# A transformer block in fp32: the head's modulation in quarter pieces, FFN weights loaded later, FFN banks preset with x2 over the gate

## Chip, cores and metric

One core of a Trainium2 chip. The metric is device time in microseconds. Abbreviations of the profile: PE is TensorE (PEld its weight loads), DVE VectorE, ACT ScalarE, POOL GpSimd, SP SyncE; a "q" behind a name is that engine's sequencer. A granted clock of 1.00 is TensorE's 2.4 GHz level.

## What is computed

Two batches of 512 tokens, 512 channels. `_attn` reads compressive memory instead of scores; only every fourth query head is used, and the four copies of a head share one result, so the kernel sums Wo over the four.

```python
mod = (silu(c) @ wmod).reshape(2, 6, 1, -1)
sa, ca, ga, sb, cb, gb = (mod[:, i] for i in range(6))
ga = (2*(ga >= 0) - 1) * maximum(abs(ga), 0.25)      # gb likewise
h = layernorm(x) * (1 + ca) + sa
x = x + ga * attn(h)
h = layernorm(x) * (1 + cb) + sb
x = x + gb * ffn(h)
# attn: sig_q = elu(h Wq' + bq) + 1; num = sig_q M; den = sig_q z + eps; (num / den) repeated 4x, times Wo'
# ffn:  x W' + b  +  2 * lora, where a softmax router over 15 entries weighs 8 experts of rank 16:
#       logits = x router' + rb; w = top-8 probabilities gathered by expert_map
#       lora = ((x A') * w) B'
```

## The kernel before

Everything is fp32, split for TensorE into a rounded part and the rest ("hi" and "lo"): a product is hi*hi, hi*lo and lo*hi. Tokens lie in 8 tiles of 128 (4 a batch). Each engine runs a hand-written order; semaphores join them.

**Transfers.** Nearly all DMAs are issued by SP, in program order; a wait on SP holds all that stands behind it. `ring` has three slots of 1 MB, filled in the order of `ITEMS` (line 54): two halves of sa/ca (mod0, mod1, each 256 columns of both), Wq in halves of four heads (wq0, wq1), the other mods, the FFN weights fw0 and fw1, the denominators' rows rb0 and rb1. `released` (218) waits until a slot's former item has been used. Wo's four copies are added up in `wosum` by DMAs of POOL with accumulation (`wo_add`, 361), in two halves a; each waits for the one before in its half.

**Head.** VectorE takes statistics of x's tiles 0 to 3 (617), POOL takes the inverse root (`rstd`, 312, a power), VectorE normalizes (`apply`, 621), TensorE transposes (`ln1_transpose`, 902). For the modulation TensorE makes rows (`mod_rows`, 875, four products in four row groups), ScalarE copies them (`mod_evac`, 415), TensorE transposes (`mod_transpose`, 890), VectorE sums the four groups (`mod_finish`, 649). Then ScalarE applies it per chunk k of 128 channels: once as the rounded part in `HT` (433 called from 541), once in full (`ln1_chunk`, 435; for two of the four chunks VectorE does it, `ln1_full`, 633), and VectorE takes the rest (`ln1_lo`, 641). POOL casts Wq per head (`wq_hi`, `wq_lo`, 328 to 341).

**Units.** `query` (924) makes one head of one batch, a unit, with 12 products of 512 columns; 16 units u. Units alternate between two banks; ScalarE and VectorE turn a unit into `sig` (475, 477, 670). Behind certain units stand the other mods (`MOD_STEPS`), the gates (`gate_cols`, `gate_transpose`, `gate_row`; the gates' rows are sent through DRAM and come back on all partitions as `gates`), LN1 of batch 1, the denominators and, behind units 13 to 15, `fold` (976), which multiplies M with `wosum`.

**Steps.** Then 8 steps s, one per tile: `project` (990, attention output), LN2 of tile s-1, `ffn` of tile s-2 (1013), `lora` of tile s-3. VectorE in step s: `attn_out` (778, x2 = x + gate * result), statistics, `route_max` and `route_weights` of tile s-2 (789, 794), `ffn_out` of tile s-3 (818). Each FFN tile has two banks of 328 columns, preset by ScalarE with the bias (`bias_init`, 511). `ffn_out` multiplies by gate b into `et`, POOL adds x2 (`residual`, 393), SP sends the tile out; for tile 7 VectorE does the addition (836). POOL casts the FFN weights after unit 15 (376 to 392), ahead of its part of the steps.

Of the kernel before, what the change touches and what calls it, by code (L numbers as in the profile page):

```python
# [54 lines left out]
LB_AT = 3 * HID  # L55


def build(nc, x_d, c_d, wmod_d, wq_d, bq_d, z_d, wo_d, m_d, fw_d, lb_d, fb_d, map_d, out_d):
    with ExitStack() as ctx:
        dscr = nc.dram_tensor("dscr", (HEADS, S), F32, kind="Internal").ap()  # L60
        gscr = nc.dram_tensor("gscr", (2, B * KC, P), F32, kind="Internal").ap()
# [29 lines left out]
        gates = sb("gates", [P, 2, B, HID])  # L91
        mrow = sb("mrow", [P, HID])
        rden_hi = sb("rden_hi", [P, TPB, 4, 2], F32R)
        et = sb("et", [P, 2, S])
        fbias = sb("fbias", [P, FW])
# [4 lines left out]
        ce = sb("ce", [P, 3, KC, B])  # L100
        zin = sb("zin", [P, HEADS])
        bqs = sb("bqs", [P, 3, HEADS])
        mods = sb("mods", [P, 4, KC, B])
        gcol = sb("gcol", [P, 3, B, KC])
# [49 lines left out]
        def mod_bank(i):  # L154
            return (ps_den if i == 1 else ps_mod)[:, :]

        def mod_row(i):
            return (rfull if i == 1 else mrow)[:, :]
# [4 lines left out]

        def ffn_et(t):

            return 0 if t == TILES - 2 else 1
# [19 lines left out]
        wq_first = sem("wq_first")  # L186
# [14 lines left out]
        fg_ready, res_ready, res_last, out_in = sem("fg_ready"), sem("res_ready"), sem("res_last"), sem("out_in")  # L201
        block = ctx.enter_context(nc.Block())

        item = {name: i for i, name in enumerate(ITEMS)}

# [5 lines left out]
        def landed(eng, name):  # L211

            eng.wait_ge(ring_in[item[name] % RING], 16 * (item[name] // RING + 1))
# [3 lines left out]
        def _(sp):  # L217
            def released(name):

                i = int(name[-1])  # L220
                if name.startswith("mod"):
                    sp.wait_ge(mod_done, i + 1)
                elif name.startswith("wq"):
                    sp.wait_ge(wqh_ready, 4 * i + 4)
                    sp.wait_ge(wql_ready, 4 * i + 4)
# [34 lines left out]
            load("wq1")  # L260
# [5 lines left out]
            for name in ITEMS[5:10]:  # L266
                load(name)
            sp.dma_start(lb_raw, lb_d).then_inc(lb_in, 16)

            def gate_rows(g):  # L270

                sp.wait_ge(grow_ready, g + 1)
                sp.dma_start(gscr[g], grow[0:B * KC, g, :]).then_inc(gate_out[g], 16)
# [896 lines left out]
```

## Time and profile before

| | us |
|---|---|
| median of 3 runs | 177.25 (176.45 to 177.35) |
| profiled execution | 174.94 |
| its span, first to last record | 173.1 |
| TensorE busy | 163.2 (94%) |
| VectorE, ScalarE, POOL busy | 103.1, 78.3, 77.2 |
| mean granted clock of TensorE | 0.992 |

The span of the trace lies 1.8 us under the same execution's time; the profiled execution itself lies 2.3 under the median of the other runs. A busy TensorE here means that products follow each other without a gap.

### The profile page before, as it was taken

To read this page: it belongs to the slowest core of one execution; us is meant where nothing else is said; L and a number is where in the kernel's file an instruction comes from. 1 tells how busy PE (TensorE), PEld (TensorE's weight loads), DVE (VectorE), ACT (ScalarE), POOL (GpSimd) and SP (SyncE) were. 2 spreads that over 40 slices of the span, in tenths; PEclk is the share of its full clock that TensorE was granted. 3 is DMA by queue.
4 is the path that set the end of the run, shared out by engine and by line. 5 is a ranking of instruction groups with operands and counts; after the bars stand their busy time and mean duration, and the time that the engine had idled before them with its cause. 6 is when DMAs were issued, how large, how long until landed. Compare 5 with 4: busy or idle time off the path is not lost.

```text
span 173.1 us, 2419 instructions
## 1 busy us (share of the span) xinstructions
PE 163.2 (94%) x842; PEld 125.3 (72%) x842; DVE 103.1 (60%) x256; ACT 78.3 (45%) x165; POOL 77.2 (45%) x99
## 2 busy tenths in 40 slices
PE   6978989899999999999999999999999999999990
PEld 2344548688556876466668898898988989899980
DVE  4824772534574376655615798776764646656683
ACT  3025565419944445656311781552543507257410
POOL 2444879800111156254993269997220312202132
PEclk9999999999999999999999999999999999999996
DMA  4999999999999999322000930000101010100104
GB/s 129 361 366 412 423 410 422 418 308 212 216 232 261 219 260 235 94 97 94 28 4 8 346 142 0 0 0 0 64 19 43 0 61 4 62 0 0 61 4 182
DMA packets 7372, 26.82 MB, mean 155 GB/s; under 512 B 1576, under 2 KB 1848, under 8 KB 5184
## 3 DMA queue, kind: packets, MB, share of 16 engines
q1 hardware_dynamic: 6352, 20.37, 31.0%
q0 software_dynamic: 864, 6.29, 17.6%
q8 instruction: 7, 0.11, 0.3%
q14 instruction: 5, 0.04, 0.1%
q10 hardware_dynamic: 144, 0.00, 0.0%
HBM read 24.52 MB, written 2.14 MB: 154 GB/s over the span
## 4 chain that ended last, share of the span: by engine, by line
PE 78%; DMA 8%; POOL 5%; DVE 4%; issue 1%; SPq 1%; ACT 1%; DVEq 0%; ACTq 0%
PE bank L1008 25%; PE bank L936 19%; PE bank L1026 5%; PE bank L1024 5%; PE bank L1025 5%; PE bank L987 4%; DMA ring<-wq_dram 4%; DMA ring<-wmod_dram 4%; POOL WQ L341 3%; PE bank L886 3%; PE bank L1045 3%; PE bank L950 2%; PE bank L921 2%; POOL WQ L334 1%; PE bank L910 1%
## 5 line engine op out<-in xcount | busy, mean ns | idle before, releaser
L936 PE MATMUL bank<-HT,WQ 128*128 128x512 f32 x192 | 48.9, 402 | 2.3 <-ACT HT L433 1.4
L936 PEld LDWEIGHTS bank<-HT,WQ 128*128 128x128 f32 x192 | 34.7, 188 | 15.2 <-issue 3.9
L433 ACT ACTIVATE bank<-bank,mods 128x128 f32<-128x128 f32 (+1 forms) x38 | 16.3, 478 | 21.3 <-PE bank L921 21.3
L1008 PE MATMUL bank<-MW_hi,ql 128*128 128x512 f32 x64 | 25.0, 391 | 0.0
L670 DVE SCALAR_TENSOR_TENSOR sig<-bank,bqs,et 128x512 f32<-128x512 f32 x16 | 12.0, 750 | 20.3 <-ACT et L477 20.3
L475 ACT ACTIVATE et<-bank,bqs 128x512 f32<-128x512 f32 x16 | 11.0, 684 | 25.9 <-PE bank L936 25.9
L1024 PE MATMUL bank<-WQ,HT 128*128 128x328 f32 x64 | 21.2, 331 | 0.0
L1026 PE MATMUL bank<-WQ,HT 128*128 128x328 f32 x64 | 20.0, 313 | 0.0
L315 POOL TENSOR_SCALAR rs<-mv 128x1 f32<-128x1 f32 (+2 forms) x11 | 2.6, 239 | 32.2 <-DVE mv L619 31.9
L395 POOL TENSOR_TENSOR x_sb<-et,x_sb 128x512 f32<-128x512 f32 x7 | 9.1, 1293 | 15.8 <-DVE et L833 15.7
L364 POOL DMA_DIRECT2D wosum<-wo_dram x6 | 5.8, 1033 | 22.9 <-DMA wosum<-wo_dram 22.9
L784 DVE TENSOR_TENSOR et<-bank,gates 128x512 f32<-128x512 f32 x8 | 5.5, 691 | 16.7 <-PE bank L1008 16.7
L1025 PE MATMUL bank<-HT 128*128 128x328 f32 x48 | 15.0, 312 | 0.0
L1008 PEld LDWEIGHTS bank<-MW_hi,ql 128*128 128x128 f32 x64 | 12.0, 188 | 2.6
L451 ACT ACTIVATE hn<-x_sb,rs 128x512 f32<-128x512 f32 x8 | 6.5, 814 | 15.0 <-POOL rs L322 15.0
L1008 PE MATMUL bank<-MW_hi,HT 128*128 128x512 f32 x32 | 13.1, 409 | 0.0
L1008 PE MATMUL bank<-MW_hi,WQ 128*128 128x512 f32 x32 | 12.6, 393 | 0.0
L631 DVE TENSOR_TENSOR HT<-bank,HT 128x512 fp32r<-128x512 f32 x16 | 10.8, 688 | 2.8 <-ACT HT L444 2.2
L1008 PE MATMUL bank<-MW_lo,HT 128*128 128x512 f32 x32 | 12.5, 390 | 0.0
L1008 PE MATMUL bank<-MW_lo,WQ 128*128 128x512 f32 x32 | 12.5, 390 | 0.0
L1024 PEld LDWEIGHTS bank<-WQ,HT 128*128 128x128 f32 x64 | 12.1, 189 | 0.0
L1026 PEld LDWEIGHTS bank<-WQ,HT 128*128 128x128 f32 x64 | 12.0, 188 | 0.0
(133 smaller groups left out, 316.1 us busy)
## 6 DMA issues: line engine op xcount, KB each, us to landing
ring<-wmod_dram SPq DMA_DIRECT2D x6, 1024.0 KB, 9.8
wosum<-wo_dram POOLq DMA_DIRECT2D x6, 1024.0 KB, 11.4
x_sb<-x_dram SPq DMA_DIRECT2D x8, 256.0 KB, 6.9
wosum<-wo_dram SPq DMA_DIRECT2D x2, 1024.0 KB, 10.7
ring<-rscr SPq DMA_DIRECT2D x2, 1024.0 KB, 5.6
out_dram<-x_sb SPq DMA_DIRECT2D x7, 256.0 KB, 2.0
ring<-fw_dram SPq DMA_DIRECT2D x2, 655.0 KB, 15.8
ring<-wq_dram SPq DMA_DIRECT2D x2, 512.0 KB, 9.3
```

Source lines behind the costliest of these rows:

```text
L395: pool.tensor_tensor(x_sb[:, t, :], et[:, ffn_et(t), :], x_sb[:, t, :], ALU.add).then_inc(res_ready, 1)
L433: return act.activation(dst, src, ACT.Identity, bias=shift, scale=scale)
L451: act.activation(ln_tile(TILES + t), x_sb[:, t, :], ACT.Identity, bias=rs[:, 1, 2, t:t + 1], scale=rs[:, 1, 1, t:t + 1]).then_inc(hn_ready, 1)
L475: act.activation(et[:, u % 2, :], ps_main[u % 2][:, :], ACT.Relu, bias=bqs[:, 2, h:h + 1], scale=-1.0).then_inc(neg_ready, 1)
L631: dve.tensor_tensor(dst[1], full, dst[0].bitcast(F32), ALU.subtract).then_inc(lo_ready, 1)
L670: dve.scalar_tensor_tensor(out=sig[b][:, h, :], in0=ps_main[u % 2][:, :], scalar=bqs[:, 1, h:h + 1], in1=et[:, u % 2, :], op0=ALU.add, op1 ...
L936: ins = pe.matmul(ps_main[u % 2][:, :], WQ[:, w, h, k, :], HT[:, b, half, k, :], start=(half == 0 and k == 0 and w == 0), stop=(half == 1 ...
L987: pe.matmul(ps_fold[h][:, :], mT[:, h, :], wosum[:, h, :], start=True, stop=True).then_inc(mw_done, 1)
L1008: ins = pe.matmul(ps_main[t % 2][:, :], lhs, MW[w][:, h, :], start=(h == 0 and a == 0 and w == 0), stop=(h == HEADS - 1 and a == 1))
L1024: pe.matmul(dst, h2[:, t % 2, 0, k, :], fhi[:, k, cols], start=False, stop=False, skip_group_check=True)
L1025: pe.matmul(dst, h2[:, t % 2, 0, k, :], flo(k)[:, cols], start=False, stop=False, skip_group_check=True)
L1026: ins = pe.matmul(dst, h2[:, t % 2, 1, k, :], fhi[:, k, cols], start=False, stop=(k == KC - 1), skip_group_check=True)
```

## The change

**Head in quarters.** sa and ca come in four pieces of 512 KB (128 channels of both), the first halves of two heads' Wq in two parts of 256 KB (two chunks of both heads each), interleaved; cin is issued by ScalarE's queue. A piece has rows of 256 columns in the front half of a bank and its transposes in the back half, alternating ps_mod and ps_den. VectorE now makes the copy of the rows (`piece_evac`, adding a tile `plus` of zeros and ones) and the sum (`piece_finish`). Units 0 and 1 run chunk by chunk. ScalarE makes the full form of chunks 1 to 3, VectorE of chunk 0. The sigmoid's division goes to POOL (a power), as do two small sums of bq. Unit 2 gets ps_den; units from 3 on swap banks, and so do the projections. POOL takes the power of tiles 4 to 7 behind head 5's casts instead of behind all. Order of wq1 and mod2 is swapped; mod2's rows come behind unit 2 instead of unit 1, its transposes behind unit 4; gate 0's columns are taken in front of sig 5 instead of sig 4.

**FFN weights.** SP waits for `wo_in[2][1]`, the landing of the last addition but two, before it issues fw0.

**FFN presets.** For tiles 4 to 7 (batch 1) POOL makes x2 / gate + bias in the ring's slots of rb0 and rb1, from a third row with 1/gate that comes with the second gate; ScalarE presets the banks with it; VectorE multiplies by the gate straight into x_sb, with no residual addition, and SP waits for VectorE. Tiles 0 to 3 stay as they were.

```diff
-MOD_STEPS = {2: 2, 8: 3, 10: 4, 13: 5}
+MOD_STEPS = {3: 2, 8: 3, 10: 4, 13: 5}
-ITEMS = ["mod0", "mod1", "wq0", "mod2", "wq1", "mod3", "mod4", "mod5", "fw0", "fw1", "rb0", "rb1"]
+ITEMS = ["mod0", "mod1", "wq0", "wq1", "mod2", "mod3", "mod4", "mod5", "fw0", "fw1", "rb0", "rb1"]
+        def q_bank(u):
+            return ps_den if u == 2 else ps_main[u if u < 2 else (u - 1) % 2]
+        def piece_bank(j):
+            return [ps_mod, ps_den][j % 2]
 # SP:
-            sp.dma_start(cin[:, :, :], c_d).then_inc(c_in, 16)
             for t in range(TPB):
                 sp.dma_start(x_sb[:, t, :], x_d[t]).then_inc(x_in[t], 16)
-            load("mod0")
-            sp.dma_start(ring[:, slot("wq0"), 0:2 * KC * D], wq_d[0][:, 0:2 * KC * D]).then_inc(wq_first, 16)
-            load("mod1")
+            load_piece(0)
+            load_part(0)
+            load_piece(1)
+            load_part(1)
+            load_piece(2)
+            load_piece(3)
+            load("wq0")
             for t in range(TPB, TILES):
                 sp.dma_start(x_sb[:, t, :], x_d[t]).then_inc(x_in[t], 16)
-            load("wq0")
+            load("wq1")
 ...
             for name in ITEMS[5:10]:
+                if name == "fw0":
+                    sp.wait_ge(wo_in[2][1], 16)
                 load(name)
 ...
-            for t in range(TILES):
-                if t < TILES - 1:
+            for t in range(TILES - 1):
+                if t < TPB:
                     sp.wait_ge(res_ready, t + 1)
-                    sp.dma_start(out_d[t], x_sb[:, t, :]).then_inc(out_in, 16)
+                else:
+                    sp.wait_ge(out_ready, 2 * (t - TPB) + 2)
+                sp.dma_start(out_d[t], x_sb[:, t, :]).then_inc(out_in, 16)
 # POOL:
-            for h in range(HEADS):
+            for i in range(2):
+                for h in range(2):
+                    part(i, h)
...
+            for h in range(2, HEADS):
                 wq_hi(h)
                 wq_lo(h)
-            rstd(2, 0, TPB, TILES)
+                if h == 5:
+                    rstd(2, 0, TPB, TILES)
+            def preset(t):
+                if t == TPB:
+                    pool.wait_ge(gate_in[1], 16)
+                    pool.wait_ge(bias_in, 16)
+                if t >= TPB + 2:
+                    pool.wait_ge(bias_set, 2 * (t - 2) + 2)
+                pool.wait_ge(x2_ready, t + 1)
+                pool.tensor_tensor(xb(t)[:, 0:HID], x_sb[:, t, :], inv_gate, ALU.mult).then_inc(pre_mul, 1)
+                pool.wait_ge(pre_mul, t - TPB + 1)
+                pool.tensor_tensor(xb(t)[:, 0:HID], xb(t)[:, 0:HID], fbias[:, 0:HID], ALU.add).then_inc(pre_ready, 1)
-                if s >= 3:
+                if 3 <= s < 3 + TPB:
                     residual(s - 3)
+                if s >= TPB:
+                    preset(s)
 # ScalarE:
             for k in range(KC):
+                act.wait_ge(piece_ready, k + 1)
                 modulate(k, 0, 0, k, HT[:, 0, 0, k, :], ps_h[k][:, :]).then_inc(hi_ready, 1)
+                if k:
+                    ln1_chunk(k)
 # VectorE:
+            def piece_evac(j):
+                dve.wait_ge(piece_done, j + 1)
+                dve.tensor_tensor(piece_row(j), piece_bank(j)[:, 0:2 * P], plus[:, :], ALU.add).then_inc(piece_row_ready, 1)
+            def piece_finish(j):
+                dve.wait_ge(pieceT_done, j + 1)
+                src = piece_bank(j)[:, 2 * P:4 * P].rearrange("p (c q r) -> p c r q", c=2, q=4)[:, :, 0:B, :]
+                dve.tensor_reduce(mods[:, j // 2, j % 2::2, :], src, AX.X, ALU.add).then_inc(piece_ready, 1)
+            apply(0)
+            apply(1)
+            apply(2)
+            piece_evac(0)
+            apply(3)
+            piece_finish(0)
+            piece_evac(1)
             ln1_full(0)
+            piece_finish(1)
             ln1_lo(0)
+            piece_evac(2)
+            piece_finish(2)
             ln1_lo(1)
+            piece_evac(3)
             ln1_lo(2)
+            piece_finish(3)
             ln1_lo(3)
 ...
-                if u in (4, 14):
+                if u in (5, 14):
                     gate_cols(u // 14)
 ...
-                tmp = et[:, ffn_et(t), :]
+                dst = et[:, 1, :] if t < TPB else x_sb[:, t, :]
 ...
-                    dve.tensor_tensor(dst, src, gates[:, 1, b, cols], ALU.mult).then_inc(fg_ready, 1)
-                    if t == TILES - 1:
-                        dve.wait_ge(fg_ready, 2 * t + half + 1)
-                        dve.tensor_tensor(x_sb[:, t, cols], src, x_sb[:, t, cols], ALU.add).then_inc(res_last, 1)
+                    ins = dve.tensor_tensor(dst[:, cols], ffn_bank(t)[half][:, 0:n], gates[:, 1, b, cols], ALU.mult)
+                    ins.then_inc(fg_ready if t < TPB else out_ready, 1)
 # TensorE:
+            piece_rows(0)
             ln1_transpose(0)
             ln1_transpose(1)
-            mod_rows(0)
+            piece_transpose(0)
             ln1_transpose(2)
             ln1_transpose(3)
-            mod_transpose(0)
...
+            piece_rows(1)
+            for k in range(KC):
+                query(0, 0, (k,))
+                if k < KC - 1:
+                    piece_transpose(k + 1)
+                query(1, 0, (k,))
+                if k < KC - 2:
+                    piece_rows(k + 2)
+                query(0, 1, (k,))
+                query(1, 1, (k,))
```

## Rows read from the trace of the kernel before

Times are in microseconds from the start of the span unless the group says otherwise.

**Rows 1.** Page, part 1: busy us (share) and instructions of each engine.

```profile
PE 163.2 (94%) x842; PEld 125.3 (72%) x842; DVE 103.1 (60%) x256; ACT 78.3 (45%) x165; POOL 77.2 (45%) x99
```

**Rows 2.** Stretches: length, busy PE PEld DVE ACT POOL, granted clock, DMA share, GB/s.

```profile
35.18:69.30 34.12, 34.12 (x178) 23.80 (x177) 17.90 (x42) 19.35 (x33) 8.67 (x10) 1.00 1.04 240
83.12:157.70 74.58, 74.58 (x410) 65.11 (x408) 47.63 (x116) 32.41 (x81) 36.46 (x46) 1.00 0.12 44
```

**Rows 3.** DMA alone by stretch: stretch, length, granted clock, DMA share, GB/s.

```profile
4.30:8.66 4.36, 1.00 1.01 358
...
13.00:17.30 4.30, 1.00 1.08 414
```

**Rows 4.** Timelines of the head: start, length, engine, line, operation, count, idle before.

```profile
3.85 0.69 DVE L617 BATCH_NORM_STATS2 stat<-x_sb 128x6 f32<-128x512 f32 x1 [0.18 <-DMA x_sb<-x_dram]
...
5.16 0.69 DVE L617 BATCH_NORM_STATS2 stat<-x_sb 128x6 f32<-128x512 f32 x1 [0.40 <-DMA x_sb<-x_dram]
...
9.14 1.00 DVE L625 TENSOR_SCALAR sig<-x_sb,mv,rs 128x512 f32<-128x512 f32 x2 [0.59 <-POOL rs L317]
...
9.63 1.07 PE L886 MATMUL bank<-ring,sct 128*32 128x512 f32 x8 [0.37 <-DMA ring<-wmod_dram]
...
12.61 1.45 ACT L433 ACTIVATE HT<-bank,mods 128x512 fp32r<-128x512 f32 x2 [1.03 <-DVE mods L654]
...
13.53 1.31 PE L936 MATMUL bank<-HT,WQ 128*128 128x512 f32 x4 [1.25 <-ACT HT L433]
...
22.78 0.62 POOL L334 TENSOR_SCALAR WQ<-ring 128x512 fp32r<-128x512 f32 x1 [1.08 <-DMA ring<-wq_dram]
```

**Rows 5.** The same view, units 2 to 5: TensorE and POOL.

```profile
23.62 5.71 PE L936 MATMUL bank<-HT,WQ 128*128 128x512 f32 x24 [0.86 <-DVE sig L670]
...
31.01 1.02 POOL L317 TENSOR_TENSOR rs<-rs,half 128x4 f32<-128x4 f32 x1
...
35.18 1.18 PE L936 MATMUL bank<-HT,WQ 128*128 128x512 f32 x4
```

**Rows 6.** Timelines: last Wo addition, first fold; view of the tile wosum: landing times.

```profile
59.87 0.86 POOL L364 DMA_DIRECT2D wosum<-wo_dram  x1 [5.04 <-DMA wosum<-wo_dram]
...
69.39 1.88 PE L987 MATMUL bank<-wosum,mT 128*128 128x512 f32 x4
...
DMA to landing us min/median/max: 9.7/11.4/15.2
```

**Rows 7.** SP timeline (gates); page part 6 (fw): count, KB, us to landing.

```profile
72.04 0.35 SPq L275 DMA_DIRECT2D gates<-gscr  x1
...
ring<-fw_dram SPq DMA_DIRECT2D x2, 655.0 KB, 15.8
```

**Rows 8.** Timelines of the tail: POOL, VectorE, SP.

```profile
167.31 2.59 POOL L395 TENSOR_TENSOR x_sb<-et,x_sb 128x512 f32<-128x512 f32 x2 [6.46 <-DVE et L833]
...
168.53 0.51 DVE L833 TENSOR_TENSOR bank<-bank,gates 128x328 f32<-128x328 f32 x1
...
169.87 0.35 DVE L836 TENSOR_TENSOR x_sb<-bank,x_sb 128x184 f32<-128x184 f32 x1
...
170.31 0.92 SPq L296 DMA_DIRECT2D out_dram<-x_sb  x2
```

**Rows 9.** Timelines of POOL and VectorE in step s = 4.

```profile
127.49 1.29 POOL L395 TENSOR_TENSOR x_sb<-et,x_sb 128x512 f32<-128x512 f32 x1 [2.12 <-DVE et L833]
...
127.99 0.82 DVE L802 TENSOR_TENSOR sm<-sm 128x15 f32<-128x15 f32 x1
```

**Rows 10.** Timelines of step s = 7 and behind it: POOL, VectorE, TensorE.

```profile
156.34 0.26 POOL L322 TENSOR_SCALAR rs<-mv,rs 128x1 f32<-128x1 f32 x1
...
156.94 0.16 DVE L799 RECIPROCAL sms<-sms 128x1 f32<-128x1 f32 x1 [0.43 <-ACT sm L528]
...
160.51 0.69 DVE L631 TENSOR_TENSOR HT<-bank,HT 128x512 fp32r<-128x512 f32 x1 [0.15 <-ACT HT L464]
...
161.81 0.40 PE L1024 MATMUL bank<-WQ,HT 128*128 128x328 f32 x1
```

More of the change, by code:

```diff
@@ L326, in _, with part @@
             rstd(1, 0, 2, TPB)
+            def part(i, h):
+                cols = slice(2 * i * D, 2 * (i + 1) * D)
+                src = ring[:, slot("wq0"), (2 * i + h) * 2 * D:(2 * i + h + 1) * 2 * D]
+                hi, lo = (WQ[:, l, h, :, :].rearrange("p k d -> p (k d)")[:, cols] for l in range(2))
+                pool.wait_ge(part_in[i], 16)
+                pool.tensor_scalar(hi, src, 1.0, 1.0, ALU.mult, ALU.mult).then_inc(parth_ready, 1)
+                pool.wait_ge(parth_ready, 2 * i + h + 1)
+                pool.tensor_tensor(lo, src, hi.bitcast(F32), ALU.subtract).then_inc(partl_ready, 1)
             def wq_hi(h):
-                if h == 0:
-                    pool.wait_ge(wq_first, 16)
-                elif h in (2, 4):
+                if h in (2, 4):
                     landed(pool, f"wq{h // 4}")
@@ L402, in _ @@
                     q_split(n)
-                if s >= 3:
+                if 3 <= s < 3 + TPB:
                     residual(s - 3)
-            residual(TILES - 3)
-            residual(TILES - 2)
+                if s == TPB - 1:
+                    pool.wait_ge(qn_ready, UNITS)
+                    for t in range(2):
+                        pool.tensor_scalar(xb(t)[:, HID:FW], fbias[:, HID:FW], 1.0, 1.0, ALU.mult, ALU.mult).then_inc(tail_in, 1)
+                if s >= TPB:
+                    preset(s)
         @block.scalar
         def _(act):
+            act.dma_start(cin[:, :, :], c_d).then_inc(c_in, 16)
             act.dma_start(bqs[:, 0, :], bq_d).then_inc(bq_in, 16)
@@ L607, in _ @@
             dve.tensor_tensor(msk[:, 1:2], ident[:, 0:1], ident[:, 1:2], ALU.add).then_inc(mask_ready, 1)
-            dve.wait_ge(ec_ready, 1)
-            step(dve.tensor_scalar(ce[:, 1, :, :], ce[:, 0, :, :], 1.0, None, ALU.add))
-            step(dve.reciprocal(ce[:, 2, :, :], ce[:, 1, :, :]))
-            dve.wait_ge(const, 1)
-            for i in range(2):
-                dve.tensor_tensor(sct[:, :, i * B:(i + 1) * B], cin[:, :, :], ce[:, 2, :, :], ALU.mult).then_inc(silu_ready, 1)
+            dve.wait_ge(mask_ready, 1)
+            step(dve.memset(plus[:, 0:P], 0.0))
+            step(dve.tensor_copy(plus[:, P:2 * P], msk[:, 1:2].broadcast_to([P, P])))
             def stats(n, layer, t):
@@ L1140 @@
     wmod = arr("L0_wmod").reshape(KC, P, 6, HID).transpose(2, 1, 0, 3)
-    halves = [np.concatenate([wmod[0, :, :, c:c + HID // 2], wmod[1, :, :, c:c + HID // 2]], 2) for c in (0, HID // 2)]
+    pieces = np.stack([np.stack([wmod[i, :, :, c:c + P] for i in range(2)], 2) for c in range(0, HID, P)])
+    halves = [pieces[c:c + 2].transpose(1, 0, 2, 3, 4) for c in (0, 2)]
+    wq = arr("L0_attn_Wq").reshape(HEADS * G, D, KC, P)[heads].reshape(2, 4, D, KC, P).transpose(0, 4, 1, 3, 2).reshape(2, P, 4 * KC * D).copy()
+    wq[0, :, 0:2 * KC * D] = wq[0, :, 0:2 * KC * D].reshape(P, 2, 2, 2 * D).transpose(0, 2, 1, 3).reshape(P, 2 * KC * D)
     whole = [wmod[i] for i in range(2, 6)]
@@ L1145 @@
         "c": arr("L0_c").reshape(B, KC, P).transpose(2, 1, 0),
-        "wmod": np.stack(halves + whole).reshape(6, P, KC * HID),
-        "wq": arr("L0_attn_Wq").reshape(HEADS * G, D, KC, P)[heads].reshape(2, 4, D, KC, P)
-        .transpose(0, 4, 1, 3, 2).reshape(2, P, 4 * KC * D),
+        "wmod": np.stack([a.reshape(P, KC * HID) for a in halves + whole]),
+        "wq": wq,
         "bq": arr("L0_attn_bq").reshape(HEADS * G, D)[heads].T,
```

251 lines of the change are left out of this document (147 added, 104 removed).

## The prediction

> **What bounds the kernel now.** I read the page's first part, then busy time by stretch, then the timeline of each engine in the stretches where TensorE is not full. TensorE is busy for 163.2 of 173.1 us [rows 1]. By stretches [rows 2] it is busy for exactly the width of the stretch from 35.18 to 69.30 and from 83.12 to 157.70, at a granted clock of 1.00 (the 2.4 GHz level), and so it is between them. So nothing but less TensorE work or an earlier start can shorten the middle: whatever the head gains, arrives at the end unchanged as long as no new wait appears, and whatever the edits do on other engines in the middle is free while it stays under that cover. Time can be won in two places: the head (up to 35.18, where unit 5 starts) and the tail (after 166, where VectorE's last results go out).
>
> In the head the first query product starts at 13.53 [rows 4]. Its chain: mod0 (1 MB) lands at 9.6, its rows, ScalarE's copy of them, the transposes, the sum, then the modulation at 12.61. Meanwhile LayerNorm's tiles 2 and 3 are ready only at 10.14 (VectorE's 9.14 + 1.00 [rows 4], behind POOL's power). Later, unit 2 starts at 23.62 after 0.86 us of wait for unit 0's sig, with mod2's rows before it, and unit 5 starts only at 35.18, because POOL takes the power for tiles 4 to 7 at 31.01, behind all eight casts of WQ [rows 5].
>
> **The change, part by part.** *Transfers.* cin leaves SP for ScalarE's queue, so the x tiles are issued 0.44 us earlier (0.43 a DMA). Between 4.30 and 8.66 the DMA engines are saturated (share 1.01) at 358 GB/s, and from 13.00 on at 414 [rows 3], so landings follow the bytes ahead. mod0 landed when 2.1 MB of its own order had gone (x 1.05, mod0 1.05), which with what ran beside it fits 358 to 366 GB/s. Piece 0 needs 1.57 MB: about 7.8. Part 0 8.5, piece 1 9.9, part 1 10.6, piece 2 12.1, piece 3 13.4, the rest of wq0 14.7, x tiles 4 to 7 16.7, wq1 19.7 (it landed at 22.78 [rows 4], behind 1.05 MB of mod2 which now comes after it), mod2 22.1.
>
> *Start of the queries.* VectorE's statistics are still bound by x's landing, and the sct product (0.24) takes up what the earlier issue gave; apply(2) stays at 9.14. Then piece_evac(0), 256 columns from PSUM, about 0.4 (two operands, one in PSUM, 512 columns take 0.69 [rows 10]), then apply(3) to 10.55. TensorE has piece 0's rows by 8.4, the first eight transposes by 9.3, two piece transposes to 10.4, eight LN transposes (1.1) to 11.5. ScalarE modulates 11.5 to 12.2: the queries start at 12.2, 1.3 us earlier. POOL has the first part (half a cast: 0.31 + 0.64) by 10.3 and the second by 11.4, so the casts don't bind. apply(3) may be held by POOL's casts (below): 0.3 us at most, kept in the range.
>
> *From there to unit 5.* Counting TensorE's work in issue order: 60 products of the five first units at 5.6 us for 24 (the row of 24 shows 5.71, of which its successor overlaps some 0.15 [rows 5]) is 14.0; piece rows 2 and 3, half of the 1.07 of [rows 4] each, 1.07; six piece transposes 0.75; mod2's rows 1.0 and transposes 0.45; sixteen LN transposes 2.1. Sum 19.4, so 31.6 with no idle time. The chunk loop has idle time: for each piece there is the round PE rows, DVE evacuation 0.4, PE transposes 0.3, DVE sum 0.2, ACT modulation 0.77, DVE lo part 0.65. TensorE has 1.4 us of queries and 0.8 of piece work per chunk against ScalarE's 1.5 (modulation and the full copy) and VectorE's 1.25. Laying it out in order, waits of 0.1, 0.1, 0.3 and 0.5 us at lo parts and modulations, 1.2 in all (bounds: 0, and 0.9 a piece more where the round is run through serially, 2.7). So unit 5 starts at 32.8 instead of 35.18: **2.4 us earlier**. Unit 2 has ps_den and waits for no sig; the power for tiles 4 to 7 comes behind head 5's casts, at 25.6 instead of 32.0, and the applies by 30.3, before TensorE wants them at about 30.6. mod2 at 22.1 is wanted at 23.4: 1.3 us of cover, the thinnest of the head. Gate 0's columns, now before sig_q(5), are done some 2 us before unit 5's last product; hidden.
>
> *FFN weights.* fw0 now waits on SP for wo_in[2][1]. Behind that wait stand fw1, lb, both gate rows, the denominators and the rb loads. The DMA share is 1.04 from 35.18 to 69.30 [rows 2], so the fw loads only move within a full queue. wo_in[2][1] landed at 59.87, when its successor was issued, and Wo's third additions need 9.7 to 15.2 us [rows 6]; the first fold took place at 69.39 without a wait. It moves to 67.0. With fw0 and part of fw1 (0.65 MB each) out of the way, [2][1] lands near 57, and [3][0] by about 65. Cost: 0, bounds 0 and 2 us (landing no earlier than before, 69.2 by the longest). fw and lb land by 57 + 15.8 [rows 7] = 73, POOL wants them after unit 15, at 77.9. The gate rows waited 16 us behind fw and lb and gates(0) was issued at 72.04 [rows 7]; it is wanted at 88. gates(1) grows by a third row, some 1.3 us of 3.8, wanted after 100. All hidden.
>
> *FFN presets.* For tiles 4 to 7 POOL does two 512-column tensor_tensors (1.29 each, the residual's row [rows 9]) instead of one, each in POOL's idle time after the residual; ScalarE's preset needs them two steps later. The steps 4 to 6 have 2.3 us of VectorE idle time and the LN2 path 5 us of cover. At the end the gain is direct: in the row of before, POOL's last residual ends at 169.9, so SP issues out[6] only then, and out[7]'s halves at 170.31 and 170.77 (0.92 for two), though VectorE has the last at 170.22 [rows 8]. Now VectorE writes x_sb itself: tile 6 by 168.5, tile 7's halves by 169.04 and 169.4 (0.51 and 0.35). SP issues 168.6, 169.1, 169.55. The last issue is **1.2 us earlier** (bounds 0.85, the two additions that go, and 1.4).
>
> *What it costs there.* POOL's preset(7) starts after its shift, 156.34 + 0.26 [rows 10], and lasts to 159.3, just where VectorE does route_weights(5), from 156.94 on [rows 10] to 158.8. Two operations of route_weights read two tensors of SBUF, and such an operation is held until POOL's ends: 0.82 instead of 0.17, ending with the residual's 127.49 + 1.29 [rows 9]. Held in both (the second by the second preset operation), hw is ready 1.5 us late, and with ffn_out(4), route_max(6) and the last lo part behind it, that lo part (160.51, 0.69) comes at 162.0, where TensorE wants it at 161.81 [rows 10]; ScalarE's last preset, behind route_exp(6), at 162.2. The last routing is a serial chain, so this goes to the end: **0.4 us** (0 where VectorE slips in between POOL's two operations, 0.8 where each successor is late too). The Trainium skill (SBUF — State Buffer, section "Who interferes with whom") says that a VectorE instruction with two SBUF inputs and a GpSimd instruction reading SBUF exclude each other for the whole instruction; by that rule the hold is that of the row, and the trace agrees.
>
> Sum: 2.4 + 1.2 - 0.4 = 3.2. The span becomes 169.9, the profiled execution 174.94 - 3.2 = 171.7. The timed runs before have a median of 177.25, 2.3 above the profiled one; I carry that distance over: **174.0**.
>
> **Rivals.**
> (a) *The pieces run serially.* Every piece waits for its whole round: TensorE idles 2.7 us in the loop instead of 1.2, and ScalarE's extra copies add 0.4 more. For it: each hop between engines costs about 0.1, and VectorE's order puts an evacuation before the lo part that TensorE waits for. Gain 1.3: 175.9.
> (b) *Small transfers are slow.* Alone at the start, the x tiles of 256 KB came at one in 1.31 us (VectorE takes the first two at 3.85 and 5.16 [rows 4]), 200 GB/s. If the pieces and parts keep that rate, piece 3 lands at 19.3, not 13.4; TensorE wants it at 15.7, so 3.6 us are lost: 177.6. It decides from a landing of piece 3 at 18.9 on. Against it: in [rows 3] 256 KB tiles and mod0 together run at 358. The Trainium skill (SBUF — State Buffer, section "The DMA setup-cost knee") wants transfers as large as they can be, as each pays a fixed time of about 2 us; it gives 224 GB/s for 256 KiB and 341 for 1 MiB, by which the pieces would come near this rival's times.
> (c) *SP's new wait takes over*, slower than before. fw0's wait holds SP until [2][1] lands; POOL's eight casts of fw stand ahead of rstd(0) on POOL, which has only 1.6 us to spare before LN2. If fw lands later than 79.9, every us delays LN2's first transposes, and from 83.2 on the whole gain is gone; with a landing time of 15.8 that needs [2][1] at 67.4 or later, 7.5 after the old 59.87. At 70, 2.6 us more: 179.9. Against it: less is in [2][1]'s way than before.
> (d) *A fold waits for Wo*: 2 us as above, 176.0.
> (e) *Better*: no waits in the chunk loop and no hold in the tail, gain 4.8: 172.4.
>
> **How the numbers follow.** Forecast 0.64, (a) 0.12, (b) 0.05, (c) 0.03, (d) 0.05, (e) 0.11. The likeliest is 174.0. The range takes (e) at its edge, (a) and (d), and leaves out (b) and (c): 172.0 to 176.3. A measurement of this kernel can tell some 0.5%, 0.9 us, so faster means under 176.4. The forecast, (e), and most of (a) and (d) are faster: 0.90; the rest of these and half of (b) within: 0.06; the rest of (b), and (c), slower: 0.04.
>
> **What would show it.** First query product near 12.2 and unit 5 at 32.8 (31.6 to 34.5); TensorE busy for the full width from there to the last step; no wait of a fold for wosum; [2][1] near 57. In the last step a 1.2 us two-source operation in route_weights(5) beside preset(7), and a TensorE wait of some 0.4 before ffn(7). The three last output DMAs issued right behind VectorE's writes, the last within 0.6 us of the last write's start. It would be wrong if mod2 lands after 23.4, if hops in the loop add up (unit 5 after 34.5), or if the distance between timed and profiled runs isn't carried over.

## The result and the profile after

| | before | after |
|---|---|---|
| median (first runs) | 176.97 us of 4 | 171.46 us of 4 |
| its range | 176.45 to 177.35 | 171.03 to 173.53 |
| profiled execution | 174.94 | 171.82 |
| its span | 173.1 | 169.2 |
| last output DMA issued | 170.77 | 166.9 |

The ratio is 0.971 (0.963 to 0.980): faster, by more than the forecast. The medians are 5.5 us apart, the spans of the two profiled executions 3.9. Two numbers for one change are the puzzle of this case; the forecast of 174.0, with a range from 172.0, took the change's own size right and its starting point wrong. Where comparisons are given, executions more than 1.5% above the fastest of their kernel are left out of the ratio, not of the lists.

The page's first part for the kernel after, which answers to [rows 1]:

```profile
PE 162.5 (96%) x858; PEld 125.6 (74%) x858; DVE 110.0 (65%) x258; ACT 77.7 (46%) x162; POOL 86.6 (51%) x115
```

TensorE is busy for 0.7 us less (163.2 before) in a span that is 3.9 shorter; VectorE has 6.9 us more and POOL 9.4, off the path. The stretches (width, then PE, PEld, DVE, ACT, POOL busy, clock, DMA share, GB/s), beside [rows 2]:

```profile
32.60:66.82 34.22, 34.22 (x179) 23.89 (x177) 19.28 (x44) 19.44 (x33) 8.18 (x10) 1.00 1.02 236
80.00:154.00 74.00, 74.00 (x402) 64.19 (x401) 50.60 (x112) 31.66 (x80) 45.12 (x56) 1.00 0.14 53
```

TensorE is busy for the full width of both, as it was before. What the head gives is carried to the end. The head, from the timeline of after (start, duration, engine, line, operation, tiles, in brackets the wait before it), beside [rows 4, 5]:

```profile
8.49 0.64 PE L984 MATMUL bank<-ring,sct 128*32 128x256 f32 x8 [1.08 <-DMA ring<-wmod_dram]
9.20 0.42 DVE L717 TENSOR_TENSOR mrow<-bank,et 128x256 f32<-128x256 f32 x1 [0.26 <-PE bank L984]
11.34 0.78 ACT L515 ACTIVATE HT<-bank,mods 128x512 fp32r<-128x512 f32 x1 [7.32 <-PE bank L1031]
12.26 0.70 PE L1061 MATMUL bank<-HT,WQ 128*128 128x512 f32 x2
...
21.24 0.62 POOL L396 TENSOR_SCALAR WQ<-ring 128x512 fp32r<-128x512 f32 x1 [1.28 <-DMA ring<-wq_dram]
23.92 1.06 PE L1007 MATMUL bank<-ring,sct 128*32 128x512 f32 x8
25.55 1.02 POOL L371 TENSOR_TENSOR rs<-rs,half 128x4 f32<-128x4 f32 x1
32.60 2.99 PE L1061 MATMUL bank<-HT,WQ 128*128 128x512 f32 x12
```

The first query product starts at 12.26 (13.53 before), unit 5 at 32.60 (35.18), mod2's rows at 23.92. From first product to unit 5, before and after, by the view of stretches:

```profile
13.53:35.18 21.65, 19.95 (x100) 13.46 (x101) 12.69 (x26) 10.97 (x18) 16.43 (x18) 1.00 1.03 417
12.26:32.60 20.34, 19.95 (x110) 13.95 (x111) 15.30 (x28) 11.23 (x17) 17.02 (x22) 1.00 1.01 397
```

So the head's 2.58 us are 1.27 of an earlier first product and 1.31 of idle time that TensorE no longer has on the way (1.70 before, 0.39 after). TensorE's waits in the whole span (wait, its releaser, total, times, longest):

```profile
PE bank L1178 <- POOL ident L354: 1.7, 1, 1.7
PE bank L984 <- DMA ring<-wmod_dram: 1.3, 2, 1.1
PE bank L1061 <- ACT HT L515: 0.2, 1, 0.2
PE bank L1161 <- DVE rrow L918: 0.2, 1, 0.2
```

1.7 is the start of the program; 1.1 of the 1.3 is the wait for piece 0. In the chunk loop the list has 0.2 for ScalarE, and before it 0.3 for piece 1 (at 11.51). Nothing in it is a fold's wait for `wosum`. The stretch where SP holds fw0 back, and the first fold:

```profile
60.93 1.00 SPq L279 DMA_DIRECT2D ring<-fw_dram  x2
61.20 0.86 POOL L426 DMA_DIRECT2D wosum<-wo_dram  x1 [4.02 <-DMA wosum<-wo_dram]
66.82 1.88 PE L1112 MATMUL bank<-wosum,mT 128*128 128x512 f32 x4
```

The tail, beside [rows 8, 10]; L470 and L472 are POOL's two operations of preset(7), L904 and L905 route_weights(5), L712 the last lo part, L935 the last `ffn_out`:

```profile
153.99 1.29 POOL L470 TENSOR_TENSOR ring<-x_sb,gate_rep 128x512 f32<-128x512 f32 x1
155.05 0.27 DVE L904 TENSOR_TENSOR sm<-sm 128x15 f32<-128x15 f32 x1
155.35 0.28 DVE L905 TENSOR_TENSOR wt<-oneh,sm 128x120 f32<-128x120 f32 x1
155.36 1.42 POOL L472 TENSOR_TENSOR ring<-ring,fbias 128x512 f32<-128x512 f32 x1
157.93 0.69 DVE L712 TENSOR_TENSOR HT<-bank,HT 128x512 fp32r<-128x512 f32 x1 [0.17 <-ACT HT L546]
165.23 1.52 DVE L935 TENSOR_TENSOR x_sb<-bank,gate_rep 128x328 f32<-128x328 f32 x4 [0.15 <-PE bank L1170]
166.51 0.84 SPq L345 DMA_DIRECT2D out_dram<-x_sb  x2
```

VectorE did meet POOL's preset, and was hardly held: 0.27 for the 15-column operation, where [rows 9] has 0.82, and 0.28 for the 120-column one, its length at 158 us in the kernel before too (L803, 0.28 at 157.83). The second ran in the gap between POOL's two operations, and POOL's second took 1.42 instead of 1.29. The last issue, 170.77 before, comes at 166.9. The head's 2.58 accounts for 168.2 of it; the other 1.3 is the tail's.

### The profile page after: what moved, and what is told of

The parts are those of the page before. It is cut to its first block, busy times and chain, and to the rows that moved or that the text cites. A ratio compares the mean times of both kernels' runs of the same rounds, so it can differ in the third digit from the quotient of the medians.

```text
span 169.2 us, 2483 instructions
## 1 busy us (share of the span) xinstructions
PE 162.5 (96%) x858; PEld 125.6 (74%) x858; DVE 110.0 (65%) x258; ACT 77.7 (46%) x162; POOL 86.6 (51%) x115
## 3 DMA queue, kind: packets, MB, share of 16 engines
q1 hardware_dynamic: 6648, 20.63, 33.5%
q0 software_dynamic: 864, 6.29, 18.5%
## 4 chain that ended last, share of the span: by engine, by line
PE 88%; DMA 5%; DVE 2%; SPq 1%; issue 1%; ACT 1%; DVEq 0%; ACTq 0%
PE bank L1133 26%; PE bank L1061 26%; PE bank L1149 5%; PE bank L1151 5%; PE bank L1150 5%; DMA ring<-wmod_dram 5%; PE bank L1112 4%; PE bank L1170 3%; PE bank L1007 2%; PE bank L1075 2%; PE bank L1042 2%; PE bank L1098 1%; PE bank L1014 1%; PE bank L984 1%; PE bank L1031 1%
## 5 line engine op out<-in xcount | busy, mean ns | idle before, releaser
L515 ACT ACTIVATE bank<-bank,mods 128x128 f32<-128x128 f32 (+1 forms) x39 | 17.0, 485 | 21.3 <-PE bank L1042 21.3
L557 ACT ACTIVATE et<-bank,bqs 128x512 f32<-128x512 f32 x16 | 11.0, 684 | 23.4 <-PE bank L1061 23.3
L886 DVE TENSOR_TENSOR et<-bank,gate_rep 128x512 f32<-128x512 f32 x8 | 5.5, 690 | 13.6 <-PE bank L1133 13.6
L712 DVE TENSOR_TENSOR HT<-bank,HT 128x512 fp32r<-128x512 f32 x16 | 11.0, 688 | 4.5 <-ACT HT L526 2.2
L698 DVE BATCH_NORM_STATS2 stat<-x_sb 128x6 f32<-128x512 f32 x16 | 10.9, 684 | 1.3 <-DMA x_sb<-x_dram 1.0
```

What stands on the lines that cost most here:

```text
L515: return act.activation(dst, src, ACT.Identity, bias=shift, scale=scale)
L557: act.activation(et[:, u % 2, :], q_bank(u)[:, :], ACT.Relu, bias=bqs[:, 2, h:h + 1], scale=-1.0).then_inc(neg_ready, 1)
L698: dve.bn_stats(stat[:, t, layer, :], x_sb[:, t, :]).then_inc(st_ready, 1)
L712: dve.tensor_tensor(dst[1], full, dst[0].bitcast(F32), ALU.subtract).then_inc(lo_ready, 1)
```

## Experiments

Each run of a kernel stands beside runs of the kernel before on the same chip.

### The three edits, one by one

Theory: head 2.4 us, tail 0.8, nothing for the FFN wait. Rival, from the result: the extra 2.3 us come from one edit that the trace does not show, the new wait of SP first of all, since it reorders a full DMA queue. First that wait alone on the kernel before:

```diff
             for name in ITEMS[5:10]:
+                if name == "fw0":
+                    sp.wait_ge(wo_in[2][1], 16)
                 load(name)
```

> The kernel before with one line more: SP waits for the landing of Wo's fourth addition (of six) before it issues fw0. Theory A (in most executions of the kernel before, though not in the profiled one, Wo's additions land after the first fold wants them, since the FFN weights take half of the DMA time beside them): about 2 us under the kernel before, near 175.0, and no wait of the first fold. Theory B (the kernel before has no such wait; the distance between its profiled and its timed runs is scatter): no change, 177.0 within 0.5, since TensorE has no gap between 35 and 157.

Median 176.42, ratio 1.004 (1.000 to 1.008): no gain, a loss of 0.4% if any. That is theory B by the ratio; its 177.0 was too high, as the kernel before has 175.61 beside this run. wo_in[2][1] did land earlier, 58.08 instead of 59.87, and the first fold, which did not wait before, does not wait now:

```profile
58.08 0.86 POOL L366 DMA_DIRECT2D wosum<-wo_dram  x1 [4.25 <-DMA wosum<-wo_dram]
69.40 1.88 PE L989 MATMUL bank<-wosum,mT 128*128 128x512 f32 x4
```

The same two lines taken out of the kernel after:

```diff
-                if name == "fw0":
-                    sp.wait_ge(wo_in[2][1], 16)
```

> The changed kernel without the wait ahead of fw0. Theory A: a fold waits for wosum, 2 to 4.5 us above the changed kernel, 173.5 to 176. Theory B: equal to it, 171.5.

Median 173.25, ratio 0.987 (0.983 to 0.991), at the lower end of theory A. Now the fold waits:

```profile
62.16 0.86 POOL L424 DMA_DIRECT2D wosum<-wo_dram  x1 [4.96 <-DMA wosum<-wo_dram]
67.78 1.98 PE L1110 MATMUL bank<-wosum,mT 128*128 128x512 f32 x4 [1.08 <-DMA wosum<-wo_dram]
```

So SP's wait is worth nothing on the old head and 1.1 us on the new one (1.08 in this trace, 0.987 against the 0.980 that the kernel after has below). The first fold needs the third addition of its own half, wo_in[3][0]. POOL issues it at the same time in both kernels, first without SP's wait, then with it:

```profile
56.34 0.86 POOL L424 DMA_DIRECT2D wosum<-wo_dram  x1 [4.92 <-DMA wosum<-wo_dram]
56.32 0.86 POOL L426 DMA_DIRECT2D wosum<-wo_dram  x1 [4.10 <-DMA wosum<-wo_dram]
```

Without the FFN weights held back it holds the fold until 67.78, with them held back it has landed before 66.82.

The presets taken out of the kernel after (residuals by POOL for all tiles but the last, banks preset with the bias alone):

```diff
-                if t < TPB:
-                    sp.wait_ge(res_ready, t + 1)
-                else:
-                    sp.wait_ge(out_ready, 2 * (t - TPB) + 2)
+                sp.wait_ge(res_ready, t + 1)
...
-                if s >= TPB:
-                    preset(s)
+            residual(TILES - 3)
+            residual(TILES - 2)
```

> The changed kernel with the FFN banks preset with the bias alone and the residual added by POOL and VectorE, as before. Both theories: the tail's gain is given back, 1.2 us (0.9 to 1.4) above the changed kernel, 172.7.

Median 173.41, ratio 0.987 (0.984 to 0.991), so the presets are worth some 1.2 us, as expected. But the spans fall in two groups: six at 170.5 to 170.7, six at 171.8 to 173.5. The profile, an execution of 172.9, has waits inside step 3 that the kernel after has not:

```profile
112.14 0.33 PE L1152 MATMUL bank<-ident,rfull 128*128 128x128 f32 x1 [0.90 <-DVE rfull L900]
114.96 0.42 PE L1161 MATMUL bank<-lb_hi,rrow 128*128 128x328 f32 x1 [0.68 <-DVE rrow L907]
```

The head alone (both of the above undone):

> The new head alone: no wait ahead of fw0, and the FFN banks and the output as before (bias preset, additions on POOL and VectorE). Theory A: the first fold comes 2.6 us earlier but Wo's additions don't, so the head's gain is lost in a wait of a fold: 0 to 1 us under the kernel before. Theory B: 2.6 us under it, the gain of unit 5's start, 174.4.

Median 174.66, ratio 0.991 (0.988 to 0.995): 1.5 us, between the two theories (0 to 1, and 2.6), as its fold waits longest of all:

```profile
68.66 1.98 PE L1101 MATMUL bank<-wosum,mT 128*128 128x512 f32 x4 [1.37 <-DMA wosum<-wo_dram]
```

Along one path the ratios give 1.5 us for the head alone, 0.8 for the presets added to it (0.991 to 0.987) and 1.1 for SP's wait added last (0.987 to 0.980), 3.5 in all before rounding. (The presets' 1.2 above is what they give when added last.) And 3.5 is no 5.5.

### Both kernels measured again

Theory now: the change is worth 3.2 to 3.6 us, and the 177.25 of before was a draw from the upper part of its own scatter. Rival: the 5.5 are real, and a profiled execution does not show them.

> The changed kernel once more, beside many runs of the kernel before on one chip. The forecast's sum of 3.2 us (3.6 if the tail's hold is left out) against the profiled execution: a ratio near 0.980, and 1 to 2 us under the kernel without the wait ahead of fw0. Rival (the change gains more in timed runs than the traces show, since 5.5 us lay between the first medians): a ratio near 0.970.

> The kernel before once more, for its scatter: single executions lay between 174.3 and 178.3. Theory: two groups, near 175.3 and near 177.4, whatever is profiled; ratio 1.000.

| | median | spans | ratio |
|---|---|---|---|
| after, 6 runs | 171.61 | 169.5 to 169.9, one 171.4 | 0.980 (0.977 to 0.984) |
| before, 12 runs | 175.33 | nine 172.7 to 173.7; 174.8, 175.4, 175.8 | 1.000 (0.997 to 1.003) |
| before, 23 runs of the same chip | 175.59 | 172.6 to 174.2; 174.8, 175.4, 175.8 | |

The kernel after comes out as at first (171.46, 171.61); the kernel before has 175.59, 1.4 under the 176.97 of its first four. The change saves 175.59 - 171.61, that is **4.0 us**, between plain medians, and (1 - 0.9803) x 175.59, that is 3.5 us, by the ratio. The middle spans, 173.1 and 169.6, are 3.5 apart too. The rival's ratio of 0.970 lies outside the interval.

Not one scatter, then, but two groups with a gap: over all series of the kernel before, 21 of 88 spans are 174.8 or more, and none lies between 174.2 and 174.8. What makes the upper group?

### What the upper group is

Three candidates: Wo's accumulating DMAs, which end at a different time in each execution; the rb rows' landing; VectorE and POOL holding each other in steps 1 to 3, as in the profile without presets. First, four of Wo's six additions are left out of the kernel before (so its `wosum` is not the full sum), which halves the DMA share from 36 to 70 us (1.03 to 0.49):

```diff
-            for g in range(1, G):
+            for g in range(1, 2):
...
-                    pe.wait_ge(wo_in[G - 1][h // 4], 16)
+                    pe.wait_ge(wo_in[1][h // 4], 16)
```

> The kernel before with only the first of Wo's three additions in each half: four DMAs of 1 MB with accumulation are left out, and the first fold waits only for the second copy. If the upper group of runs, near 177.4, comes from folds that wait for Wo or from DMA load in the middle, all runs lie near 175. If it comes from the head or from engines that hold each other, the groups stay.

Median 176.25, ratio 1.002 (0.998 to 1.005), four of 12 spans from 174.8 up: the high spans stay, so the additions are not their cause. (One span, 174.5, lies in the gap here.) Its profile has a span of 174.8, at the lower edge of the upper group, and shows it from inside. The rows for its first line landed late enough to be waited for, 0.48 us. VectorE from step 1's normalizations on, first in the profiled execution of before, then in this one:

```profile
99.27 2.50 DVE L700 TENSOR_TENSOR sig<-sig,ring 128x512 f32<-128x512 f32 x4
102.51 0.95 DVE L786 TENSOR_TENSOR x_sb<-et,x_sb 128x512 f32<-128x512 f32 x1
104.96 2.72 DVE L700 TENSOR_TENSOR sig<-sig,ring 128x512 f32<-128x512 f32 x4
```

```profile
99.02 3.59 DVE L700 TENSOR_TENSOR sig<-sig,ring 128x512 f32<-128x512 f32 x4 [0.48 <-DMA ring<-rscr]
103.25 1.78 DVE L786 TENSOR_TENSOR x_sb<-et,x_sb 128x512 f32<-128x512 f32 x1
106.46 3.59 DVE L700 TENSOR_TENSOR sig<-sig,ring 128x512 f32<-128x512 f32 x4
...
111.24 0.69 DVE L802 TENSOR_TENSOR sm<-sm 128x15 f32<-128x15 f32 x1
111.97 1.31 DVE L803 TENSOR_TENSOR wt<-oneh,sm 128x120 f32<-128x120 f32 x1
```

Four normalizations take 3.59 instead of 2.50, an addition 1.78 instead of 0.95, the next four 3.59 instead of 2.72, and the 15-column operation 0.69 instead of 0.17 (the 120-column one is held in both, 1.26 at 109.91 in before). Each has two sources in SBUF and lies beside POOL's splits of `sig`, the first of them beside one at 100.59. The kernel before holds VectorE there too, only less; an execution of the upper group is one where more of these meet. Two of TensorE's waits in the upper execution, which the lower one has not:

```profile
PE bank L1036 <- DVE rfull L809: 1.1, 1, 1.1
PE bank L1045 <- DVE rrow L816: 0.7, 1, 0.7
```

And the stretch from 100 to 125, first the upper one, then the profiled execution of before:

```profile
100.00:125.00 25.00, 23.19 (x130) 20.37 (x130) 21.59 (x41) 10.62 (x27) 17.99 (x19) 1.00 0.05 20
```

```profile
100.00:125.00 25.00, 25.00 (x144) 22.63 (x143) 19.77 (x44) 12.41 (x30) 18.73 (x22) 1.00 0.07 29
```

TensorE loses 1.81 us at a clock of 1.00, and the two spans are 1.7 apart (174.8 and 173.1). The profile without presets, the other kept one of a high span, has the same picture: four normalizations in 3.60, an addition of 1.77, TensorE busy for 23.42 of the 25 us. The middles of the two groups are 173.1 and 175.4; no execution of the kernel before that lies in the upper one was profiled, so the rest of the distance is not accounted for.

The landing of the rb rows is the candidate that is left for what tips an execution over. The kept profiles of kernels with reading splits are eleven. In the two high ones VectorE waited for the rows, 0.48 and 0.29 us, and began the normalizations 3.75 and 3.56 us after the start of `attn_out`'s product (L784 at 95.27, L700 at 99.02). In the other nine it waited 0.17 at most, began them after 3.24 to 3.44, and the four took 2.50 to 2.53. That goes together in all eleven; an experiment that moves the landing was not made.

If POOL's side of the hold is the cause, the group must go when POOL's split reads nothing. So POOL's twelve operations on the splits of batch 1 become memsets (that part of q is zero). A part of the edit, done alike where POOL takes only the lo part:

```diff
                 pool.wait_ge(qn_ready, n + 1)
+                if b:
+                    pool.memset(qhi[b][:, h, :].bitcast(F32), 0.0).then_inc(qh_pool, 1)
+                    pool.memset(ql[b][:, h, :].bitcast(F32), 0.0).then_inc(ql_pool, 1)
+                    return
```

> The kernel before, but POOL's twelve operations on the second batch's queries in steps 1 to 3 write zeros instead of splitting (memsets, which read nothing; the attention output of batch 1 is wrong). Theory (the 2 us between single executions, and the 2.3 us between the first median and the profiled execution, come from VectorE and POOL holding each other in steps 1 to 3, seeded by a late landing of the rb rows): no execution more than 1 us above the lowest, median 0.3 to 0.8 us under the kernel before, near 175.0, first normalizations 2.5 us for four. Rival (the scatter is that of the DMAs in the head): the same spread of 3 us as before.

> The same replacement in the changed kernel. Theory: all executions near 171.3, those 1.5 us above (one in five so far) gone; ratio to the kernel before 0.977 to 0.980. Rival: spread as before.

> The kernel before with the wait ahead of fw0, and with the same replacement. The wait alone measured 0.4% above the kernel before. If that is only the held state coming up more often: equal to the kernel before with the replacement, within 0.3 us. If the wait costs something of its own: 0.8 us above it.

| POOL's splits of batch 1 as memsets | median | highest span | ratio to before |
|---|---|---|---|
| before | 175.63 (12 runs) | 173.7 | 1.000 (0.997 to 1.003) |
| before + SP's wait | 175.46 (12) | 174.2 | 1.000 (0.996 to 1.003) |
| after | 171.39 (6) | 169.8 | 0.976 (0.972 to 0.981) |

No span of the upper group in 24 executions of the kernel before with and without SP's wait, where 21 of 88 would let one expect five or six; and the operations beside the memsets are at their short times:

```profile
98.90 2.50 DVE L707 TENSOR_TENSOR sig<-sig,ring 128x512 f32<-128x512 f32 x4 [0.15 <-DMA ring<-rscr]
102.12 0.69 DVE L793 TENSOR_TENSOR x_sb<-et,x_sb 128x512 f32<-128x512 f32 x1
102.07 0.53 POOL L351 MEMSET ql<- 128x512 f32 x1
```

A memset is also shorter than what it replaces, 0.53 against 1.29 and 0.62, and POOL's busy time from 100 to 125 us falls from 18.73 to 10.88. So the runs show that the groups need POOL's splits, and the short VectorE operations show that the hold goes with them; how much is due to the reads and how much to the shorter operations, they do not separate. In the kernel before with SP's wait and memsets VectorE did wait 0.28 for the rb rows, began 3.55 after the product, and the four still took 2.50: the late start alone does not lengthen them.

The median of before stays, since most executions are in the lower group anyway; where the expectation had it fall, that part was wrong. SP's wait alone is now neutral within the interval: its 0.4% came with more executions of the upper group (5 of 12), and five of 12 against 21 of 88 is too few to say that the wait makes them more frequent. A second scatter lies outside the span: between an execution's span and its time there are 1.7 to 3.0 us, and nothing here explains the difference.

### The hold in the tail

The forecast had VectorE held twice beside preset(7), 0.4 us to the end; there VectorE was hardly held at all. A filler ahead of the preset shifts POOL so that VectorE must meet an operation:

```diff
+                if t == TILES - 1:
+                    pool.tensor_scalar(xb(t)[:, 0:HID], x_sb[:, t, :], 1.0, 1.0, ALU.mult, ALU.mult).then_inc(filler, 1)
+                    pool.wait_ge(filler, 1)
                 pool.tensor_tensor(xb(t)[:, 0:HID], x_sb[:, t, :], inv_gate, ALU.mult).then_inc(pre_mul, 1)
```

> The changed kernel with one more POOL operation (512 columns, 0.62 us) ahead of the last tile's preset, so that the preset's multiplication lies over both two-source operations of route_weights(5) on VectorE. If the hold is what the forecast charged the tail with: the first of them lasts about 1.0 us, the second about 1.3, the last lo part is some 1.3 us late, and the end 0.9 us (0.4 to 1.3) later than the changed kernel. If TensorE's and ScalarE's cover hides it: no change.

```profile
155.73 1.28 POOL L473 TENSOR_TENSOR ring<-x_sb,gate_rep 128x512 f32<-128x512 f32 x1
156.08 0.96 DVE L907 TENSOR_TENSOR sm<-sm 128x15 f32<-128x15 f32 x1
157.07 0.28 DVE L908 TENSOR_TENSOR wt<-oneh,sm 128x120 f32<-128x120 f32 x1
157.09 1.42 POOL L475 TENSOR_TENSOR ring<-ring,fbias 128x512 f32<-128x512 f32 x1
158.96 0.69 DVE L715 TENSOR_TENSOR HT<-bank,HT 128x512 fp32r<-128x512 f32 x1 [0.16 <-ACT HT L549]
```

The first operation is held, 0.96, until POOL's ends at 157.01; the second slips in at 157.07, before POOL's next at 157.09. The second operation was thus not held in either run. The last lo part comes 7.55 us after the same kernel's last `et` product (151.41), against 7.54 (150.39 to 157.93) without the filler, and the median is 171.11, ratio 0.978 (0.973 to 0.982). The held first operation costs nothing: it puts this chain back by some 0.7 us (its `rfull` operation comes 6.29 after the `et` product, 157.70 against 151.41; without the filler it comes 5.59 after it), and the lo part still waits for ScalarE (0.16). The 1.5 us of the forecast, with both held, did not come about here either, so what it would cost is not shown. The Trainium skill (SBUF — State Buffer, section "Who interferes with whom") has two such instructions exclude each other for the whole instruction; the trace agrees (0.96 here, 1.78 in the upper group).

### Moving work out of step 3

If step 3 is where the upper group decides, unloading VectorE there should help the kernel after too. Tile 0's `lora` goes from step 3 to step 4, with VectorE's `ffn_out(0)`; `hw_transpose(0)` and VectorE's `hw_lo(0)` stay in step 3 but move behind its FFN products and `ln2_lo`. A part of the edit:

```diff
+                if s == 4:
+                    lora(0)
                 project(s, last[:2])
...
-                if s >= 3:
+                if s >= 4:
                     lora(s - 3)
```

> The changed kernel with TensorE's routing transpose of tile 0 behind that step's FFN products instead of between them, its lora products in the next step, and VectorE's operations for it moved likewise. Where an execution is held in steps 1 to 3, TensorE waited 1.6 to 1.8 us for these two. Theory: the executions 1.5 us above the others go, the median stays (171.3 to 171.6) or falls by some tenths. Rival: the wait only moves to the next step's products, same spread.

Median 171.93, ratio 0.982 (0.976 to 0.988), spans 169.5 to 170.7: none above 171, but three at 170.5 and more, so no better in the median. The kernel after has an upper execution in 2 of 10 (171.6 and 171.4, against at most 169.9); six runs can't tell whether it has them less often here. The profile kept (169.5) has no wait in steps 1 to 3, as the kernel after has none, so it can't show where the wait would have gone. No kernel that computes everything came out measurably faster than the kernel after.

## Why the prediction was right or wrong

**The step that failed** is the last one: "the timed runs before have a median of 177.25, 2.3 above the profiled one; I carry that distance over: 174.0". The distance is no property of the kernel. In 76 later runs the medians of before are 175.61 (30 runs), 175.59 (23) and 175.49 (23), 0.6 above the profiled 174.94. The first four runs lay at 176.45 to 177.35, where the upper group lies. Their spans are not known. Of the 88 later executions 21 are at 176.45 or more, so four of four would be a chance of 1 in 300: that they were plain draws is hardly the whole of it, and what raised them, the chip or something else, stays open. The same sum from the profiled execution, 174.94 - 3.2, gives 171.7; measured were 171.46 and 171.61. That it comes so near is partly luck: from the 175.6 of many runs the same 3.2 would give 172.4. The range was built around the wrong starting point and ended at 172.0, above both. Its text names this as one of three things that would make it wrong, but gave it neither a chance nor a place in the range.

**The sum of the change** held: 3.2 forecast, 3.5 by ratio on one chip; the two profiled spans are 3.9 apart, and spans of the lower groups vary by 0.8 (after, 169.1 to 169.9) and 1.8 (before, 172.4 to 174.2) among themselves. By parts, in the first profile of each kernel:

| step | forecast | measured |
|---|---|---|
| first query product | 12.2 | 12.26 |
| piece 0 landed | 7.8 | 8.4 |
| TensorE's work from first product to unit 5 | 19.4 | 19.95 busy |
| waits on that way | 1.2 | 0.4 |
| mod2 landed | 22.1, wanted 23.4 | 23.9 |
| unit 5 starts | 32.8 | 32.60 |
| wo_in[2][1] landed | 57 | 60.9 to 61.2 |
| the tail's gain | 1.2 | 1.3 |
| hold beside preset(7) | -0.4 | 0, also with the first operation held |

*Head.* Right in size, 2.4 against 2.6 here, from errors that offset each other: the waits were put 0.8 us too high (0.39 idle against 1.2), the work 0.55 too low (19.95 against 19.4). Piece 0 landed late, and TensorE waited 1.08 for it, but the first product still started at 12.26, as the transposes and the LN chain behind it took less than was laid out. In other executions it did not: the kernel after measured again waits 1.65 for piece 0, and has its first product at 13.14 and unit 5 at 33.37. Over the kept profiles unit 5 starts at 31.97 to 33.67 with the new head (eight, middle 32.88) and at 34.63 to 35.24 with the old one (six, middle 34.95). That is 2.1 us, and with the tail's 1.3 it makes 3.4, near the 3.5 of the ratio, where the first two profiles alone make 3.9. The transfers: piece 0 landed at 8.4, behind the forecast's 7.8; from 4.30 to 8.46 the kernel after moved 321 GB/s, where [rows 3] has 358 for the like stretch of before. Rival (b) fell: the six pieces and parts, of 512 and 256 KB, and what follows them ran at 363 to 427 GB/s in the slices from 8.5 to 29.6 us, as many are queued at once, and after the first piece TensorE waits for pieces 0.3 us in all. The Trainium skill (SBUF — State Buffer, section "The DMA setup-cost knee") has each transfer pay about 2 us; by the slices of the profile's page, it does not add up here for transfers queued behind each other.

*mod2* was the thinnest cover, as said, and it gave out: it landed after 23.4, which the prediction calls a sign of being wrong, and its rows' first weight load waited 0.35 us for it. TensorE's list has no wait there, so it cost nothing.

*SP's wait.* "[2][1] lands near 57" failed by 4 us: with fw0 held back it landed at 60.9 by SP, 61.20 by POOL's issue, later than the 59.87 of before by the same issue. The later time goes with the new head, as that issue stands at 63.21 with the head alone and 62.16 without SP's wait; why, no run shows. How much SP's wait takes back varies: 1.8 us on the old head (58.08), and on the new one the issue lies at 58.99 to 62.88 in six profiles, against those 62.16 and 63.21 without it. Yet the cover held, as the fold found `wosum` ready. "Cost 0" was right, rival (c) did not come; but the forecast missed the wait's use. Without it the earlier fold waits 1.1 us, with the head alone 1.4: the bound "2 us" and rival (d) are real, and it is this wait that takes them away.

*Presets.* The direct gain is 1.3 (forecast 1.2). The 0.4 for the hold was a mis-sized term, measured 0: the gap between POOL's two operations let VectorE in both times, and where the first operation was held, ScalarE was later still. With it went the signs named for the last step: no two-source operation of 1.2 us, and no wait of 0.4 before ffn(7). The gain in the median, 1.2 without presets against with them, contains a second part that was not seen: without them half of the executions (6 of 12) are in an upper group.

## What to carry to other kernels

Take a change's size against the same kind of number: spans against spans, medians against medians of many runs. A distance between one profiled execution and three timed ones is not a constant until it has been seen several times; put it into the range, not into the sum. Then ask of each edit what it needs from the others: SP's wait is worth nothing until something brings the fold forward, and the head loses 1.1 us without it. A kernel whose VectorE and POOL run close to the path in the same steps can have two times, and a profile shows only the one it fell into.

## What was unexpected of the hardware

- The hold between VectorE and POOL comes with two groups of executions some 2 us apart (21 of 88 in the upper), and it takes little to tip it: the two high profiles began step 1's normalizations 3.56 and 3.75 us after `attn_out`'s product began, the nine others 3.24 to 3.44. That the landing of the rb rows tips it was not tried and stays open; that POOL's splits are needed was (0 of 24 with memsets).
- VectorE got in between two operations of POOL in both executions of the last step looked at here: a gap of some 0.08 us was enough (VectorE at 155.35, POOL at 155.36), and POOL's next then took 1.42 instead of 1.29.
- Accumulating DMAs fill the queue at a lower rate. With them the DMA share is 1.02 at 236 GB/s (32.60 to 66.82); before them the page has 363 to 427. With four of the six left out, the share from 36 to 70 us falls from 1.03 to 0.49 and the rate from 235 to 126 GB/s. By the page's queues, POOL's own moved 6.29 MB in 18.5% of the span, about 200 GB/s of a full share; the one that carries SP's moved 20.63 MB in 33.5%, about 364.
- A power on POOL grew with its columns even where these are few: 1.67 us for 128x8 (L364, at 4.46), 1.02 for 128x4 (L371, at 25.55), 0.71 and 0.74 for 128x2 (L371, at 6.49 and 7.61).
